# Cross attention of a decoder layer: probabilities normalised before they are turned, parts stacked through DRAM, another order of work

## What was changed

In the cross phase the sums are taken by DVE from the probabilities, half a tile of slots at a time, and POOL multiplies the probabilities by their inverses before they are turned; the values come padded, so that two slots of a pair add into one 32-row strip of PSUM and the product has its final layout. The two turns of the result, their copy and the division go. The maxima are negated on ACT and used as the bias of 8 exponentials per tile, straight from PSUM, in place of DVE's subtraction. Key and query parts are written to DRAM and read back into the stacks (the key stack's other halves are zeroed once), where POOL masked keys and copies went from SBUF to SBUF. The self attention phase stores the folded weights already split, and the cross phase loads both parts. The order of work is new on every engine.

```diff
 # PE, one step
-                if s.cross:
-                    turn_x(0)
...
-                else:
-                    scores(0)
-                    pieces(0, 1)
-                turn_v()
+                scores(0)
+                turn_x(0)
+                turn_x(1)
+                pieces(0)
...
+                turn_v()
...
+                pieces(6)
+                scores(1)
+                pieces(7, 8)
+                turn_probs(0)
+                pieces(9, 10, 11)
+                mix_values(0)
+                scores(2)
+                pieces(12)
+                project(0, 0)
+                pieces(13, 14, 15)
+                turn_probs(1)
+                scores(3)
+                pieces(16)
+                mix_values(1)
+                project(0, 1)
...
-                for t in range(1, TILES):
-                    first = 5 * t + 1
-                    scores(t)
-                    mix_values(t - 1)
-                    pieces(first)
-                    turn_oT(t - 1)
-                    pieces(first + 1, first + 2)
-                    turn_o(t - 1)
-                    pieces(first + 3, first + 4)
-                    project(t - 1, 0)
-                    turn_probs(t)
-                    project(t - 1, 1)
...
-                    for j in range(SLOTS):
-                        rows = slice(DP * (j % 4), DP * (j % 4 + 1))
-                        ins = nc.tensor.matmul(o_ps[rows, (j // 4) * P:(j // 4 + 1) * P],
-                                               v[:, t * SLOTS + j], probsT[:, j * P:(j + 1) * P],
-                                               start=True, stop=True)
+                    for w in range(2):
+                        for r in range(PAIRS):
+                            j = 2 * r + w
+                            ins = nc.tensor.matmul(o_ps[DP * r:DP * (r + 1), 0:P],
+                                                   v[:, t * PAIRS + r, DP * w:DP * (w + 1)],
+                                                   probsT[:, j * P:(j + 1) * P], start=(w == 0), stop=(w == 1))
-                def turn_oT(t):
...
-                def turn_o(t):
...
 # ACT
-                    nc.scalar.activation(probs[:, t % 2], probs[:, t % 2], ACT.Exp, scale=CROSS_SCALE
-                                         ).then_inc(probs_ready, 1)
+                    for half in halves:
+                        if half == 0:
+                            act.wait_ge(s_top, m * TILES + (t + 1))
+                            nc.scalar.activation(negtop[:], top[:], ACT.Copy, scale=-CROSS_SCALE
+                                                 ).then_inc(negtop_ready, 1)
+                            act.wait_ge(negtop_ready, m * TILES + (t + 1))
+                        for j in range(half * SH, (half + 1) * SH):
+                            ins = nc.scalar.activation(probs[:, t % 2, j], s_ps[:, j * P:(j + 1) * P], ACT.Exp,
+                                                       scale=CROSS_SCALE, bias=negtop[:, j:j + 1])
+                        ins.then_inc(exp_done, 1)
 # DVE
-                def shift(t):
...
-                def scale_o(t):
...
+                    nc.vector.tensor_reduce(total[:, t % 2, js], probs[:, t % 2, js], AX.X, ALU.add
+                                            ).then_inc(total_done, 1)
...
+                    nc.vector.reciprocal(inv[:, t % 2, js], total[:, t % 2, js]).then_inc(inv_done, 1)
 # POOL
-                    weights(s.n, VALUE)
-                    mask_k(s)
...
+                for half in range(2):
+                    pool.wait_ge(inv_done, (s.m * TILES + t) * 2 + (half + 1))
+                    js = slice(half * SH, (half + 1) * SH)
+                    nc.gpsimd.tensor_tensor(probs[:, t % 2, js], probs[:, t % 2, js],
+                                            inv[:, t % 2, js].unsqueeze(2).broadcast_to([P, SH, P]), ALU.mult
+                                            ).then_inc(probs_ready, 1)
 # SP
+                sp.dma_start(f32(wh[:, u]), tile_of(w_folded_hi, g + first)).then_inc(w_loaded[u], 16)
+                sp.dma_start(f32(wl[:, u]), tile_of(w_folded_lo, g + first)).then_inc(w_loaded[u], 16)
...
+                    sp.dma_start(k_parts[0], f32(kh[:])).then_inc(k_hi_stored, 16)
...
+                    sp.wait_ge(k_hi_stored, s.n * 16 + 16)
+                    stack_keys(s.par, 0, k_parts[0])
+                    stack_keys(s.par, 2, k_parts[0])
...
 # self attention, DVE and ACT
+                    nc.vector.tensor_tensor(foldl[:, cols], v_ps[:], f32(foldh[:, cols]), ALU.subtract
+                                            ).then_inc(v_copied, 1)
...
-                    act.dma_start(tile_of(w_folded, m), fold[:]).then_inc(fold_stored, 16)
+                    act.dma_start(tile_of(w_folded_hi, m), f32(foldh[:])).then_inc(fold_stored, 16)
+                    act.dma_start(tile_of(w_folded_lo, m), f32(foldl[:])).then_inc(fold_stored, 16)
```

More of the change, by code:

```diff
@@ L127, in _ @@
             nc.vector.memset(eps[:], EPS).then_inc(mix_steps, 1)
-            dve.wait_ge(masks_built, 11)
+            dve.wait_ge(masks_built, 8)
             nc.vector.tensor_reduce(same_m[:], ident[:].rearrange("p (k j) -> p j k", j=MS), AX.X,
-                                    ALU.add).then_inc(mix_steps, 1)
-            nc.vector.tensor_reduce(pairmask[:], slotmask[:].rearrange("p (r w) -> p w r", w=2), AX.X,
                                     ALU.add).then_inc(mix_steps, 1)
@@ L338, in self_attention_phase @@
         nat = sb("sa_nat", [P, D])
[L339 removed]
+        foldh = sb("sa_foldh", [P, D], F32R)
+        foldl = sb("sa_foldl", [P, D], F32R)
         u_ps = [bank(f"sa_u{i}") for i in range(2)]
@@ L632, in copy_fold @@
                     if half == 0:
-                        act.wait_ge(fold_stored, m * 16 + 16)
-                    nc.scalar.activation(fold[:, half * HALF:(half + 1) * HALF], v_ps[:], ACT.Copy
-                                         ).then_inc(v_copied, 1)
+                        act.wait_ge(fold_stored, m * 32 + 32)
+                    nc.scalar.activation(foldh[:, half * HALF:(half + 1) * HALF], v_ps[:], ACT.Copy
+                                         ).then_inc(fold_hi, 1)
                 def store_fold():
@@ L722, in softmax @@
                     dve.wait_ge(exp_done, i)
[L723 to L726, removed]
+                    nc.vector.tensor_reduce(total[:], probs[:], AX.X, ALU.add).then_inc(soft_steps, 1)
+                    dve.wait_ge(soft_steps, done + SUMMED)
+                    nc.vector.reciprocal(inv[:], total[:]).then_inc(soft_steps, 1)
+                    dve.wait_ge(soft_steps, done + INVERTED)
                     nc.vector.tensor_tensor(probs[:], probs[:], inv[:].unsqueeze(2).broadcast_to([P, BLK, QW]),
-                                            ALU.mult).then_inc(probs_ready, 1)
-                    dve.wait_ge(probs_ready, i)
+                                            ALU.mult).then_inc(soft_steps, 1)
+                    dve.wait_ge(soft_steps, done + SCALED)
                     dve.wait_ge(diag_zeroed, 1)
@@ L746, in add_projected, with low_fold @@
                         nc.vector.tensor_tensor(part, pr_ps[half][:], part, ALU.add).then_inc(pr_free, 1)
+                def low_fold(half):
+                    if not s.steady:
+                        return
+                    dve.wait_ge(fold_hi, m * 2 + (half + 1))
+                    cols = slice(half * HALF, (half + 1) * HALF)
+                    nc.vector.tensor_tensor(foldl[:, cols], v_ps[:], f32(foldh[:, cols]), ALU.subtract
+                                            ).then_inc(v_copied, 1)
                 def next_moments(t):
@@ L754, in step @@
                 next_moments(0)
+                low_fold(0)
                 low_o(1)
@@ L793, in cross_attention_phase @@
     CRAW = 4
-    STACK = 16 * PARTS * PAIRS
-    OUT, VALUE, KEY, QUERY = range(4)
-    ITEMS = 4
+    KSTACK = 16 * PARTS * 2
+    QSTACK = 16 * PARTS
     DP = 32
+    SH = SLOTS // 2
+    VW = 2 * (DK + DP)
     with ExitStack() as ctx:
@@ L834, in cross_attention_phase @@
         top = sb("ca_top", [P, SLOTS])
[L835 to L839, removed]
+        negtop = sb("ca_negtop", [P, SLOTS])
+        total = sb("ca_total", [P, 2, SLOTS])
+        inv = sb("ca_inv", [P, 2, SLOTS])
+        oh = sb("ca_oh", [P, 2, P], F32R)
+        ol = sb("ca_ol", [P, 2, P], F32R)
         u_ps = [psum(f"ca_u{i}") for i in range(2)]
@@ L852, in cross_attention_phase @@
         c_split = sem("ca_c_split")
-        wraw_loaded = [sem(f"ca_wraw_loaded{i}") for i in range(2)]
-        w_hi = sem("ca_w_hi")
-        w_split = sem("ca_w_split")
+        w_loaded = [sem(f"ca_w_loaded{u}") for u in range(U)]
+        owraw_loaded = sem("ca_owraw_loaded")
+        ow_hi = sem("ca_ow_hi")
+        ow_split = sem("ca_ow_split")
         u_done = sem("ca_u_done")
@@ L862, in cross_attention_phase @@
         v_placed = sem("ca_v_placed")
-        km_ready = sem("ca_km_ready")
```

(233 more changed lines are left out.)

155 lines of the change are left out of this document (58 added, 97 removed).

## The computation

```python
def proj(x, W, bias):
    y = x @ W.T + bias
    y = y.reshape(b, s, H, dk, M)              # H 16, dk 16, M 4
    return jnp.transpose(y, (0, 2, 1, 3, 4))
qh, kh, vh = proj(q, Wq, bq), proj(k, Wk, bk), proj(v, Wv, bv)
def interfere(x):
    return x + 0.1 * amp[0] * jnp.einsum('bhsdi,hij->bhsdj', x, interference)
qh, kh, vh = (interfere(qh), interfere(kh), interfere(vh))
scores = jnp.einsum('bhqdm,bhkdm->bhqkm', qh, kh) / math.sqrt(dk)
weights = jax.nn.softmax(scores, axis=3)
out = jnp.einsum('bhqkm,bhkdm->bhqdm', weights, vh)
out = jnp.transpose(out, (0, 2, 1, 3, 4)).reshape(b, s, dm)
return out @ Wo.T + bo
...
x = x + attn(_layernorm(x))
x = x + xattn(_layernorm(x), ctx_4096, ctx_4096)
x = x + ffn(_layernorm(x))
```

## Baseline

| | before |
|---|---|
| time, median of 3 runs | 3619.1 us (3616.62 to 3624.29) |
| profiled execution, its own time | 3618.95 us |
| its span | 3616.8 us |
| mean granted TensorE clock | 0.977 of full speed |
| PE busy | 3440.5 us (95%) |
| DVE busy | 1494.1 us (41%) |
| ACT busy | 1185.0 us (33%) |
| POOL busy | 1250.3 us (35%) |
| DMA | 431.16 MB, mean 119 GB/s |

### Profiler output for the unedited kernel

One profiled execution on the slowest core, in us unless ns is written; L12 is line 12 of the kernel. 1 busy time (PEld: TensorE's weight loads), 2 busy tenths in 40 slices (PEclk: granted clock), 3 DMA queues, 4 the chain that ended last, 5 costly groups with the idle time before them and its releaser, 6 DMA issues. The chain is left out here.

```text
span 3616.8 us, 49438 instructions
## 1 busy us (share of the span) xinstructions
PE 3440.5 (95%) x18100; PEld 2677.0 (74%) x18100; DVE 1494.1 (41%) x2238; ACT 1185.0 (33%) x1679; POOL 1250.3 (35%) x563
## 2 busy tenths in 40 slices
PE   6999999999999999999999679989979999998999
PEld 5888887888878888878787467767767777763587
DVE  3232332323332232423232446656656665652453
ACT  3232232323233232323222235445444454440110
POOL 4334343434324343434342334434334443320000
PEclk9999999999999999999999889999999999999999
DMA  4323233323333232332221254544555455534032
GB/s 168 106 94 113 89 135 130 115 93 106 127 128 117 93 110 93 128 134 89 85 93 53 108 150 128 173 146 137 156 152 137 129 161 162 141 88 157 35 133 76
DMA packets 137253, 431.16 MB, mean 119 GB/s; under 512 B 24112, under 2 KB 24112, under 8 KB 137144
## 3 DMA queue, kind: packets, MB, share of 16 engines
q1 hardware_dynamic: 131384, 408.58, 35.1%
q10 hardware_dynamic: 5760, 20.97, 1.4%
HBM read 316.21 MB, written 37.75 MB: 98 GB/s over the span
## 5 line engine op out<-in xcount | busy, mean ns | idle before, releaser
L446 POOL TENSOR_TENSOR sa_wl<-sa_wraw,sa_wh 128x1024 fp32r<-128x1024 f32 x192 | 458.2, 2402 | 777.3 <-ACT sa_wh L597 777.3
L53 PE MATMUL sa_u<-sa_ln_xh,sa_wh 128*128 128x512 f32 x1536 | 628.5, 409 | 4.4 <-DVE sa_ln_xl L254 4.4
L54 PE MATMUL sa_u<-sa_ln_xl,sa_wh 128*128 128x512 f32 x1536 | 599.7, 390 | 0.0
L55 PE MATMUL sa_u<-sa_ln_xh,sa_wl 128*128 128x512 f32 x1536 | 599.3, 390 | 0.0
L457 POOL TENSOR_TENSOR sa_pl<-sa_praw,sa_ph 128x1024 fp32r<-128x1024 f32 x128 | 318.0, 2516 | 446.4 <-ACT sa_ph L649 446.4
L53 PE MATMUL sa_pr<-sa_ph,sa_oh 128*128 128x512 f32 x1024 | 428.6, 419 | 0.1
L746 DVE TENSOR_TENSOR sa_acc<-sa_pr,sa_acc 128x512 f32<-128x512 f32 x256 | 176.9, 692 | 569.3 <-PE sa_pr L55 569.3
L54 PE MATMUL sa_pr<-sa_pl,sa_oh 128*128 128x512 f32 x1024 | 400.8, 391 | 0.0
L55 PE MATMUL sa_pr<-sa_ph,sa_ol 128*128 128x512 f32 x1024 | 400.0, 391 | 0.0
L738 DVE TENSOR_TENSOR sa_ol<-sa_o,sa_oh 128x512 fp32r<-128x512 f32 x128 | 88.6, 692 | 718.5 <-ACT sa_oh L661 718.5
L53 PEld LDWEIGHTS sa_u<-sa_ln_xh,sa_wh 128*128 128x128 f32 x1536 | 289.3, 188 | 83.6 <-issue 24.2
(11 more groups left out here) (185 smaller groups left out, 5765.7 us busy)
## 6 DMA issues: line engine op xcount, KB each, us to landing
sa_wraw<-in_wqkv SPq DMA_DIRECT2D x192, 512.0 KB, 3.5
sa_praw<-in_wproj SPq DMA_DIRECT2D x128, 512.0 KB, 3.5
ca_wraw<-w_folded SPq DMA_DIRECT2D x96, 512.0 KB, 3.2
ca_kstack<-ca_kmh SPq DMA_DIRECT2D x256, 128.0 KB, 2.4
ca_wraw<-in_wo SPq DMA_DIRECT2D x33, 512.0 KB, 4.2
ca_kstack<-ca_kml SPq DMA_DIRECT2D x128, 128.0 KB, 2.4
ca_qstack<-ca_qh SPq DMA_DIRECT2D x256, 64.0 KB, 2.5
sa_nat<-in_w_nat SPq DMA_DIRECT2D x24, 512.0 KB, 4.7
```

The source lines that it names most:

```text
L53: nc.tensor.matmul(out, ah, bh, start=(first and i == 0), stop=False)
L54: nc.tensor.matmul(out, ah, bl, start=False, stop=False)
L55: ins = nc.tensor.matmul(out, al, bh, start=False, stop=(last and i == len(parts) - 1))
L446: nc.gpsimd.tensor_tensor(wl[:, u % 3], wraw[:, u % 3], f32(wh[:, u % 3]), ALU.subtract).then_inc(w_split, 1)
```

## Expected

TensorE was taken to set the cross phase's pace, so what leaves it counts, if the new order keeps it fed. Sum: 3619 - 98 (turns and wait) - 10 (breaks) + 5 (start, boundaries) = about 3516 us, between 3485 and 3560.

## On the chip

Faster: a run takes 1.6% less time than it did.

The changed kernel takes 3560.3 us (median of 4 runs, 3556.73 to 3563.07) against 3620.8 us before: a ratio of 0.9839, 95% interval 0.9823 to 0.9854, 60 us less. The forecast was 103 us less.

A forecast was written before the change was run, and what follows sets the result against it.

The forecast's parts named there:

- the turns, their wait and the breaks: TensorE, cross phase: 98 us saved by removing the turns and their wait on DVE, 10 us by less broken float32r runs.
- The overlap of the transfers: Cross phase: weights loaded in both halves and stacks read back from DRAM raise traffic, but each has most of a step.
- the trip through DRAM among its ways to slower: Longer engine chain or DRAM trip: TensorE waits about 1 us more per tile, 128 tiles, about 3640 us; slower 0.05.
- The price of the 12 turns a step: TensorE, cross phase: 8 oT and 4 o transposes plus the wait for DVE, 3.05 us a step, 98 us for 32.
- 10 us more for fewer breaks: TensorE, cross phase: runs of float32r matmuls are broken less often, a further 10 us gained.
- The cover of the chain from scores to turned probabilities: Cross phase: a tile's chain over ACT, DVE and POOL takes under 8 us, covered by 9 to 18 us of matmuls.
- the other engines under the step: Cross phase: the engines other than TensorE should stay under the step of some 33 us.
- The self attention phase did not move: Self attention phase: forecast not to move.
- The 5 us added for the start and the boundaries: Cross phase: 5 us lost to zeroing the key stack at the start and to block boundaries, where scores now come first.

## Review

### Why the prediction missed

The direction was right and the size was not: 103 us were forecast, 60 came, and the time lies 0.3 us beyond the upper edge of the range. The main cause of the shortfall is a wait for the query stacks that the new order of transfers made. With the next step's key weights moved ahead on the transfer queue, and nothing else changed, the kernel took 3525.9 us against 3560.3: 34 of the 43 missing us.

In the forecast's own terms: 108 us were counted for the turns, their wait and the breaks, and 69 came; nothing was counted for the way of the queries, and it cost 34; the rest of the change gained 26 us, where the sum had it cost 5. The turns were priced 39 us too high and the rest 31 us too low; these two nearly cancel, which is luck, and what is left of the miss is the way of the queries.

**The overlap of the transfers, each of which "has most of a step": the step that failed.** The forecast asked whether transfers fit into a step of some 33 us. The query stacks don't have a step. The query unit ends with the sixteenth of 24 pieces, and the next step's first scores want the stacks. In a step of the trace of the changed kernel ACT has the high part ready and its store is issued at 2243.25 us, the loads of the stacks are issued at 2249.16 us and land 4.0 us after (median), and the scores start at 2254.64 us (start us, us, instruction):

```profile
2254.04 0.40 PE L55 MATMUL ca_o_ps<-ca_owh,ca_ol 128*128 128x512 f32 x1
2254.64 0.74 PE L1092 MATMUL ca_s<-ca_kstack,ca_qstack 96*128 96x256 f32 x4 [0.20 <-DMA ca_qstack<-q_parts]
2255.21 0.40 PE L53 MATMUL ca_u<-ca_ch,ca_wh 128*128 128x512 f32 x1
```

So about 11 us are to be had, and the trip takes them all. Half of it is standing behind others: the 256 KB stores were issued after six key loads and 1 MB of weights that nobody needed for another 12 us, and took 5.8 us to land (median), where they took 3.2 us with the weights sent earlier. The amount of traffic is not what changed: DMA was as busy with the weights moved (0.69 of the phase in both); what changed is what was under way when the stores were issued. With the weights moved the wait for the query stacks fell from 24.8 us in 23 steps to 8.9 us in 2, and a plain step settled at 31.3 us. Filling the query stacks from SBUF, as before the change, gave 3533.7 us and the same step. The forecast had named the trip through DRAM among its ways to slower, at about 1 us of wait per tile; it came to 34 us for 128 tiles, about a quarter of that, and the sum had no term for it.

The waits in the rows are only 15.9 us of the 34, and another 16.2 us show as less busy time of TensorE for the same 17,716 matmuls:

```profile
PE 3363.7 (95%) x17716; PEld 2632.1 (75%) x17716; DVE 1510.8 (43%) x2413; ACT 1213.9 (34%) x2478; POOL 1168.4 (33%) x655
```

A good part of that is wait, too. The same place with the weights moved:

```profile
2246.86 0.40 PE L55 MATMUL ca_o_ps<-ca_owh,ca_ol 128*128 128x512 f32 x1
2247.09 0.65 PE L1092 MATMUL ca_s<-ca_kstack,ca_qstack 96*128 96x256 f32 x4
2247.57 0.40 PE L53 MATMUL ca_u<-ca_ch,ca_wh 128*128 128x512 f32 x1
```

Without a wait the scores start 0.23 us after the matmul ahead of them, and the matmul behind them 0.48 us later; with a wait that the row puts at 0.20 us it is 0.60 and 0.57 us. Summed over the first scores of all 32 steps, the distances from start to start are 58.5 and 21.3 us in the changed kernel and 36.4 and 18.3 us with the weights moved: 25 us of the 34. The remaining 9 us may be the clock, which stood at the lower of its two levels (1.2 GHz) for 112.7 us of the cross phase in the one profile and for 78.7 us in the other. But other executions of the changed kernel took the same time at a higher mean clock (0.977 and 0.978 of full speed, 0.975 in the profile), so this part isn't settled.

The Trainium skill, "DMA: Bandwidth & Descriptors", section "Queues, rings and completion order", says that on each DMA engine descriptors are consumed in ring order. The trace agrees as far as it shows: 5.8 us behind the weights, 3.2 us without them.

**The price of the 12 turns a step, 98 us by their busy time and their wait, and 10 us more for fewer breaks: too high.** This took the busy time of a group for time that TensorE can give to others. The timeline of before shows what a turn holds up (start us, us, instruction):

```profile
2230.08 0.39 PE L55 MATMUL ca_u<-ca_ch,ca_wl 128*128 128x512 f32 x1
2230.31 0.38 PE L1123 MATMUL ca_o_ps<-ident,ca_oT 128*128 128x128 f32 x2
2230.44 0.48 PE L53 MATMUL ca_u<-ca_ch,ca_wh 128*128 128x512 f32 x1
2230.76 0.40 PE L54 MATMUL ca_u<-ca_cl,ca_wh 128*128 128x512 f32 x1
...
2231.92 0.27 PE L1131 MATMUL ca_o_ps<-ident,ca_o 128*128 128x128 f32 x1
2231.94 0.47 PE L53 MATMUL ca_u<-ca_ch,ca_wh 128*128 128x512 f32 x1
```

Two turns of oT have 0.38 us of busy time, yet the next matmul starts 0.13 us after them; the turn of o has 0.27 us, and the next starts after 0.02 us. The first float32r matmul behind them then takes 0.32 us to the next start where 0.23 is usual. That is 0.13 + 0.09 + 0.02 + 0.09 = 0.33 us a tile, 1.3 us a step, not 2.7. Twelve dead turns a step, put back in the kernel with query stacks from SBUF, where hardly anything else held TensorE, cost 28 us in all and 1.22 us a plain step, while the rows gave them 83.9 us of busy time. Taking the turns out of the kernel before, with their copy, the division (so without any normalisation) and their waits, gave 69 us.

The Trainium skill, "Perfetto Trace Analysis", section "Tensor Engine Instruction (MATMUL, LD_WEIGHTS)", says that the profiler estimates the end of a TensorE instruction, and its section "Identifying the Most-Contended Engine" that matmul busy time is not a good measure of how close a kernel is to the engine's peak, because pipelined instructions look smaller in the trace. Here busy time was a poor measure of what turns cost as well, but the other way round: 83.9 us of it went for 28 us.

**What the sum left out, in the other direction.** With the queue mended the whole change is worth 3620.6 - 3525.9 = 95 us, 26 more than the turns and their chain alone (69 us). About half of it is the start of the phase: from its first matmul to its first scores it took 55.7 us in the kernel with the turns taken out and 43.2 us with the queue mended, where the first scores waited 18.7 and 7.1 us for the query stacks. The rest lies in the steps; a plain one is 31.3 us against 32.1. Part of that shows: a piece or more now stands between the turn of the probabilities and the product with the values, whose wait for ACT's copy was 15.7 us there and is 2.9 us here. The remainder was not taken apart. So the forecast of 3516 us would have come near, by a price that was too high and a gain that wasn't counted.

**The cover of the chain from scores to turned probabilities, and the other engines under the step: right in plain steps.** An exponential cost 0.28 us, a product on POOL 1.04 us, and TensorE waited 1.2 us in the whole phase for POOL's products. In the steps just ahead of a block boundary and in the last one the projection waited for the split (14.5 us in 8 places, 2.7 us in 3 before). The self attention phase did not move by more than 3 us: the first matmul of the cross phase starts at 2048.7 us before and at 2045.9 us after.

**The 5 us added for the start and the boundaries: near, but by luck.** The two steps around a new block took 93.2, 92.8 and 82.9 us before and 91.9, 91.5 and 82.1 us after, 1 us less each time, where two plain steps at 31.3 us would be 5.4 us less: some 13 us lost at the three boundaries against the price of a plain step. The start, for which time was added, gained 11 us instead: from the phase's first matmul to its first scores it is 53.8 us before and 42.9 us after, and the wait of the first scores for the query stacks there fell from 18.2 to 4.3 us. The wait of about 10 us at the first scores of a new block ("issue", two times) is in both kernels, 19.0 and 21.0 us. During each of these waits the data queue kept the DMA engines busy 97% of the time or more, and at least two transfers of instructions ran; that TensorE's instructions came late is a guess, and no run tested it.

### What to carry to other kernels

A transfer's time is not set by its size alone; what was issued ahead of it on its queue counts too (5.8 us against 3.2 us here). Order the issues by when their data are wanted, and check for each one the stretch between what makes it ready and what needs it, not the length of a step. Price a matmul that you take away by the distance from its start to the next start, with what it does to the one behind it, not by its busy time. And when putting work back costs less than it should (14 us, then 28 us), look for another wait that hides it, take that wait away and measure again.

### What the runs showed of the hardware

- A 128x128 turn in float32 has 0.27 us in the profile's rows, and between float32r matmuls it delayed the next start by 0.02 to 0.03 us alone and by 0.13 to 0.14 us as a pair (most of the 128 places each in the kernel before); the first float32r matmul behind it took 0.32 us to the next start instead of 0.23.
- A 256 KB store to DRAM landed in 2.0 us (median, the keys' low part), and in 5.8 us (the queries' high part) behind six loads of 128 KB and two of 512 KB on the same queue; with the two of 512 KB sent earlier it landed in 3.2 us.
- Dead work on TensorE cost half as much in a kernel that waited for a transfer (14 us) as in one that didn't (28 us).
- A wait of 0.20 us in a row of TensorE cost 0.37 us from start to start and 0.09 us more in the matmuls behind it.
